# Graph, mixer and expert layers: key/value tiles dealt over the edge chunks, carry transposes moved, residual sums on ScalarE

## What was changed

The front keeps five key/value tiles; the rest is dealt over twelve places of a chunk: before each of the four groups of fill scans, after the products, the logits, the maxima and the weights, before each later group of state scans, and at the end. For that the two scan loops are written out, without a loop register. Within a key/value tile the scaling of the tile before now comes ahead of the tile's own reduction (and on ScalarE its root ahead of the square). TensorE turns the carry after two of the five early gradients, the carried rows after the third. `acc + xn2`, before a GpSimd addition of two tensors, is now `acc * (1 + rstd) - mean * rstd` on ScalarE, one instruction a tile.

```diff
-KV_FIRST = 12
-BACKGROUND = [(0, 1, 1, 1, 1, 1), (3, 1, 1, 1, 1, 1), (1, 0, 1, 1, 1, 2), (5, 1, 1, 1, 1, 1), (5, 1, 1, 1, 1, 1), (0,) * 6]
-GELUS = [(0,) * 6, (0,) * 6, (5, 3, 0, 0, 0, 4), (4, 0, 0, 0, 0, 4), (0,) * 6, (0,) * 6]
+KV_FIRST = 5
+STEPS = 12
+STEP_FILL, STEP_PRODUCT, STEP_LOGIT, STEP_MAX, STEP_WEIGHT, STEP_SCAN, STEP_END = 0, 4, 5, 6, 7, 8, 11
+BACKGROUND = [(0, 1, 1, 1, 0, 1, 1, 1, 1, 1, 1, 1),
+              (0, 1, 1, 1, 0, 1, 1, 1, 1, 1, 1, 1),
+              (1, 0, 0, 0, 0, 1, 1, 1, 1, 1, 0, 0),
+              (2, 1, 1, 1, 0, 1, 1, 1, 1, 1, 0, 0),
+              (2, 2, 2, 2, 0, 1, 1, 0, 0, 0, 0, 0),
+              (0,) * 12]
...
             for q in QUADS:
-                pool.wait_ge(xn2_ready, q[-1] + 1)
-                ts = slice(q[0], q[-1] + 1)
-                gp.tensor_tensor(acc[:, ts, :], acc[:, ts, :], xn2[:, ts, :], ALU.add).then_inc(acc_step, 1)
...
             def square_tile(t):
+                if t >= 1:
+                    kv_root(t - 1)
                 act.wait_ge(kv_done, t + 1)
...
-                if t >= 1:
-                    kv_root(t - 1)
...
+            act.wait_ge(sums_ready, 1)
+            for t in range(T):
+                sc.activation(acc[:, t, :], acc[:, t, :], ACT.Identity, scale=rstd[:, t, :], bias=mv[:, t, 0:1]).then_inc(acc_step, 1)
...
-            pe.wait_ge(state_ready, C)
-            for q in range(2, 5):
-                grad_xn(q)
-
             pe.wait_ge(cat_ready, 1)
             for n in range(3):
                 last = tr(bank[0][0:KR + K, n * 128:n * 128 + Q], cat[:, n, :], ident[:, :])
             last.then_inc(cat_turned, 1)
+            grad_xn(2)
             pe.wait_ge(car_ready, 1)
             for n in range(2):
                 last = tr(bank[6][0:Q, n * 128:n * 128 + KR + K], rows[:, 2 + n, 0:Q], ident[0:KR + K, 0:KR + K])
             last.then_inc(car_turned, 1)
+            for q in range(3, 5):
+                grad_xn(q)
...
             def kv_tile(t):
+                if t >= 1:
+                    kv_scale(t - 1)
                 dve.wait_ge(sq_ready, t + 1)
...
-                if t >= 1:
-                    kv_scale(t - 1)
...
-                with dve.Fori(0, K) as k:
+                for k in range(K):
+                    background(c, STEP_FILL + k)
                     for r in range(R):
...
-                with dve.Fori(0, K) as k:
+                for k in range(K):
+                    if k:
+                        background(c, STEP_SCAN + k - 1)
...
+            dve.wait_ge(xn2_ready, T)
+            link(v.scalar_tensor_tensor(mv[:, :, 0:1], mv[:, :, 0:1], -1.0, rstd[:], ALU.mult, ALU.mult))
+            v.tensor_scalar(rstd[:], rstd[:], 1.0, None, ALU.add).then_inc(sums_ready, 1)
```

More of the change, by code:

```diff
@@ L48 @@
 HCH = EP // HCE
-KV_FIRST = 12
-BACKGROUND = [(0, 1, 1, 1, 1, 1), (3, 1, 1, 1, 1, 1), (1, 0, 1, 1, 1, 2), (5, 1, 1, 1, 1, 1), (5, 1, 1, 1, 1, 1), (0,) * 6]
-GELUS = [(0,) * 6, (0,) * 6, (5, 3, 0, 0, 0, 4), (4, 0, 0, 0, 0, 4), (0,) * 6, (0,) * 6]
+KV_FIRST = 5
+STEPS = 12
+STEP_FILL, STEP_PRODUCT, STEP_LOGIT, STEP_MAX, STEP_WEIGHT, STEP_SCAN, STEP_END = 0, 4, 5, 6, 7, 8, 11
+BACKGROUND = [(0, 1, 1, 1, 0, 1, 1, 1, 1, 1, 1, 1),
[4 rows of a table added]
+              (0,) * 12]
+GELUS = [(0,) * 12, (0,) * 12,
+         (8, 0, 0, 0, 0, 0, 0, 0, 4, 0, 0, 0),
+         (0, 4, 0, 0, 0, 0, 0, 0, 4, 0, 0, 0),
+         (0,) * 12, (0,) * 12]
 SCATTER_COL = 62
@@ L338, in build @@
         grad_added = sem("grad_added")
-        factors_ready = sem("factors_ready")
+        factors_ready, sums_ready = sem("factors_ready"), sem("sums_ready")
         relu_done = sem("relu_done")
@@ L468, in _ @@
             for g in range(G):
-                sp.wait_ge(acc_step, NQ + (g + 1) * GT * TOP)
+                sp.wait_ge(acc_step, T + (g + 1) * GT * TOP)
                 for a, b in PARTS:
@@ L542, in _ @@
                                       in_offset=bass.IndirectOffsetOnAxis(ap=end_row[:, t:t + 1], axis=0)).then_inc(agg_in[t // 4], 16)
-            for q in QUADS:
-                pool.wait_ge(xn2_ready, q[-1] + 1)
-                ts = slice(q[0], q[-1] + 1)
-                gp.tensor_tensor(acc[:, ts, :], acc[:, ts, :], xn2[:, ts, :], ALU.add).then_inc(acc_step, 1)
             for n in range(M // PIECE):
@@ L699, in _ @@
             for c in range(C):
-                act_background(c, 0)
+                for step in range(STEP_FILL, STEP_PRODUCT):
+                    act_background(c, step)
                 copy_pieces(c)
-                act_background(c, 1)
-                act_background(c, 2)
+                for step in range(STEP_PRODUCT, STEP_MAX):
+                    act_background(c, step)
                 edge_exps(c)
-                act_background(c, 3)
-                act_background(c, 4)
-                act_background(c, 5)
+                for step in range(STEP_MAX, STEPS):
+                    act_background(c, step)
             for n in range(4):
@@ L1301, in fill_rows @@
                 n, cs = FILL_AT[c + 1] - FILL_AT[c], slice(FILL_AT[c], FILL_AT[c + 1])
-                with dve.Fori(0, K) as k:
+                for k in range(K):
+                    background(c, STEP_FILL + k)
                     for r in range(R):
-                        col = zd[:, 0:n, bass.ds(k * R + r, 1)].rearrange("p j a -> p (j a)")
-                        last = v.tensor_tensor_scan(col, same_psum[:, cs], col, init[:, bass.ds(k * R + r, 1)], ALU.mult, ALU.add)
+                        f = k * R + r
+                        col = zd[:, 0:n, f:f + 1].rearrange("p j a -> p (j a)")
+                        last = v.tensor_tensor_scan(col, same_psum[:, cs], col, init[:, f:f + 1], ALU.mult, ALU.add)
                     last.then_inc(fill_done, 1)
@@ L1315, in edge_chunk @@
                 lo_ = we_ = logit[:, :, 0:n].rearrange("p k j -> p j k")
-                background(c, 0)
                 dve.wait_ge(zs_in[c], 16 * n)
@@ L1322, in edge_chunk @@
                                     st[:, o - z0:o - z0 + w, 0:KR], ALU.mult).then_inc(zd_used, 1)
-                background(c, 1)
+                background(c, STEP_PRODUCT)
                 dve.wait_ge(zd_used, PIECE_AT[c + 1])
                 v.tensor_reduce(lo_, z.rearrange("p j (k r) -> p j k r", r=R), AX.X, ALU.add).then_inc(zd_free, 1)
-                background(c, 2)
+                background(c, STEP_LOGIT)
                 dve.wait_ge(zd_free, c + 1)
@@ L1339, in edge_chunk @@
                 v.tensor_tensor(dm_, dm_, forget[:, cs, :].to_broadcast([Q, n, K]), ALU.add).then_inc(exp_in, 1)
-                background(c, 3)
+                background(c, STEP_MAX)
                 dve.wait_ge(exp_done, 2 * c + 2)
@@ L1344, in edge_chunk @@
                 link(v.tensor_tensor(z4, z4, we_.rearrange("p j (k a) -> p j k a", a=1).to_broadcast([Q, n, K, R]), ALU.mult))
-                background(c, 4)
+                background(c, STEP_WEIGHT)
                 def state_scan(col, fac, init):
                     return v.tensor_tensor_scan(col, fac, col, init, ALU.mult, ALU.add)
-                with dve.Fori(0, K) as k:
-                    fac = rescale[:, bass.ds(k, 1), 0:n].rearrange("p a j -> p (a j)")
+                for k in range(K):
+                    if k:
+                        background(c, STEP_SCAN + k - 1)
+                    fac = rescale[:, k, 0:n]
                     for r in range(R + 1):
                         f = k * R + r if r < R else k + KR
-                        last = state_scan(st[:, :, bass.ds(f, 1)].rearrange("p j a -> p (j a)"), fac,
-                                          0.0 if c == 0 else s_last[:, bass.ds(f, 1)])
+                        last = state_scan(st[:, :, f:f + 1].rearrange("p j a -> p (j a)"), fac,
+                                          0.0 if c == 0 else s_last[:, f:f + 1])
                     last.then_inc(scan_done, 1)
@@ L1358, in edge_chunk @@
                 dve.wait_ge(state_ready, c + 1)
-                background(c, 5)
+                background(c, STEP_END)
             dve.wait_ge(bias_in, 48)
@@ L1587, in _ @@
                 for k, top in enumerate((c1, c2)):
-                    dve.wait_ge(acc_step, NQ + (g * TOP + k) * GT)
+                    dve.wait_ge(acc_step, T + (g * TOP + k) * GT)
                     for u in range(GT):
```

## The program it belongs to

```python
xn = layernorm(x)
# graph part: K=4 heads of R=16, segments are the edges of one destination
ZU = einsum('nd,kdr->knr', xn, U)
logits = (ZU[:, src] * ZU[:, dst]).sum(-1) / sqrt(R)
alpha = exp(logits - seg_max[:, dst]); alpha = alpha / (seg_sum[:, dst] + 1e-16)
agg = segment_sum(alpha[..., None] * ZU[:, src], dst)
Z_half = 0.5 * xn + 0.5 * einsum('k,knr,kdr->nd', softmax(head_w), agg, U)
residual = Z_half - (Z_half @ Dmat.T) @ Dmat
gnn = relu(Z_half + 0.5 * (residual @ Dmat) - 0.05)
# mixer: q, k, v = split(xn @ w_qkv + b_qkv); k, v normalised per head
kv = einsum('bhnd,bhne->bhde', k, v) / N
mix = gelu((q @ kv + xn) @ w1 + b1) @ w2 + b2 + xn
x = x + gnn + mix
# experts: two of eight per token
t = layernorm(x)
x = x + t + sum_e combine[:, e] * (gelu(t @ w1[e] + b1[e]) @ w2[e] + b2[e])
```

## Where the time went without the edit

| engine | busy us | share of the span |
|---|---|---|
| TensorE (PE) | 541.5 | 57% |
| VectorE (DVE) | 624.4 | 65% |
| GpSimd (POOL) | 590.3 | 62% |
| ScalarE (ACT) | 190.3 | 20% |

### Its profile

The page is one execution under the profiler, slowest core; times in us unless marked ns, Lnnn a source line. Parts: engine busy times, 40 slices in busy tenths (PEclk is TensorE's granted clock), DMA queues, the critical chain, the costliest instruction groups (busy, mean ns, idle before and its releaser), DMA issues.

```text
span 954.8 us, 9658 instructions
## 1 busy us (share of the span) xinstructions
PE 541.5 (57%) x2319; PEld 374.8 (39%) x2320; DVE 624.4 (65%) x1661; ACT 190.3 (20%) x435; POOL 590.3 (62%) x614
## 2 busy tenths in 40 slices
PE   1936766897262663266426716242994288888810
PEld 1936642444031332133213303131774176666610
DVE  3699963225989589925994997972786923333326
ACT  1405001010320130004104102000332143333300
POOL 1067777777775777777777777504831657777710
PEclk9955555555565565555857555556875589999965
DMA  6189111311144141412341441210180023223368
GB/s 155 28 301 385 35 25 31 136 26 26 26 142 149 27 141 27 156 26 66 102 157 26 136 156 26 65 81 16 38 315 28 11 79 97 92 96 97 100 154 256
DMA packets 45888, 96.36 MB, mean 101 GB/s; under 512 B 16739, under 2 KB 30110, under 8 KB 44449
## 3 DMA queue, kind: packets, MB, share of 16 engines
q1 hardware_dynamic: 21135, 64.65, 19.5%
q0 software_dynamic: 20384, 29.24, 12.3%
q10 hardware_dynamic: 4338, 2.12, 0.9%
HBM read 52.56 MB, written 44.36 MB: 102 GB/s over the span
## 4 chain that ended last, share of the span: by engine, by line
DVE 42%; PE 24%; issue 12%; POOL 8%; DMA 5%; ACT 4%; DVEq 2%; ACTq 2%; SPq 1%; POOLq 0%
DVE edge_buf L1348 8%; DVE zd_buf L1305 6%; PE bank L881 6%; POOL expert_rows L570 5%; POOL xn_grad L558 3%; DVE edge_buf L1344 3%; DVE edge_buf L1137 3%; DVE zd_buf L1137 3%; DMA xT<-expert_rows 3%; DVE bank L1325 2%; PE bank L912 2%; PE bank L938 2%; DVE zd_buf L1321 2%; PE bank L799 2%; PE bank L970 2%
## 5 line engine op out<-in xcount | busy, mean ns | idle before, releaser
L503 POOL DMA_INDIRECT edge_buf<-zu_table,src_i x416 | 393.2, 945 | 134.0 <-issue 126.5
L881 PE MATMUL bank<-wkv,xT 128*125 128x512 f32 x100 | 92.7, 1081 | 76.4 <-DVE hbuf L1239 75.3
L924 PE MATMUL bank<-w_sb,hbuf 128*125 128x256 f32 x100 | 46.0, 607 | 70.2 <-DVE acc L1256 70.2
L1348 DVE TENSOR_TENSOR_SCAN edge_buf<-bank,s_last,edge_buf x340 | 85.0, 333 | 1.1 <-issue 0.7
L1554 DVE TENSOR_TENSOR zd_buf<-bank,hbuf 128x256 f32<-128x256 f32 x56 | 23.8, 425 | 79.6 <-PE bank L1044 79.6
L570 POOL DMA_INDIRECT expert_rows<-zd_buf,out_row x56 | 56.9, 1016 | 25.2 <-issue 14.9
L1305 DVE TENSOR_TENSOR_SCAN zd_buf<-bank,z_last,zd_buf 128x84 f32 (+1 forms) x256 | 72.4, 367 | 0.0
L881 PEld LDWEIGHTS bank<-wkv,xT 128*125 128x125 f32 x100 | 28.4, 314 | 104.8 <-DVE hbuf L1239 77.7
L558 POOL DMA_INDIRECT xn_grad<-xn_table,in_row x56 | 54.8, 978 | 21.3 <-issue 16.1
L1245 DVE TENSOR_REDUCE ss<-hbuf 125x16 f32<-125x512 f32 x25 | 17.1, 685 | 73.8 <-ACT hbuf L673 73.6
L1034 PE MATMUL bank<-wq,wkv 128*128 128x128 f32 x448 | 62.1, 283 | 0.0
(11 more groups left out here) (341 smaller groups left out, 1102.2 us busy)
## 6 DMA issues: line engine op xcount, KB each, us to landing
zd_rows<-hbuf SPq DMA_DIRECT2D x1, 13312.0 KB, 48.2
edge_states<-edge_buf SPq DMA_DIRECT2D x4, 3024.0 KB, 9.5
zd_buf<-zd_rows SPq DMA_DIRECT2D x4, 2688.0 KB, 9.4
edge_buf<-zu_table,src_i POOLq DMA_INDIRECT x416, 2.4
edge_buf<-expert_rows SPq DMA_DIRECT2D x4, 1120.0 KB
acc<-in_x SPq DMA_DIRECT2D x5, 560.0 KB
xn_table<-edge_buf SPq DMA_DIRECT2D x5, 560.0 KB
out<-acc SPq DMA_DIRECT2D x5, 560.0 KB
```

Source lines behind the costliest of these rows:

```text
L503: gp.indirect_dma_start(out=slot[c % 2][:, j, 0:KR], out_offset=None, in_=zu_dram, in_offset=bass.IndirectOffsetOnAxis(ap=src_i[:, AT[c] + ...
L881: mm(bank[t % 2][0:P, :], xT[:, c, t * P:(t + 1) * P], wkv[:, c, :], start=c == 0, stop=False)
L924: mm(y_psum, hT[:, g % 2, m, u * P:(u + 1) * P], w2_sb[:, m, :], start=m == 0, stop=False)
L1348: return v.tensor_tensor_scan(col, fac, col, init, ALU.mult, ALU.add)
```

## Timing with the edit

Faster: a run takes 1.3% less time than it did.

The changed kernel takes 940.34 us (median of four runs, 938.54 to 941.21) against 953.74 us before (947.75 to 956.06): a ratio of 0.9868, with a 95% interval of 0.9828 to 0.9909. The profiled execution took 938.54 us, with a span of 936.3 us.

The account below looks back on a forecast made before the run. The kernel looks bound by VectorE, but in the edge stage GpSimd's gathers were taken to set the pace. Gains of 7.2 + 2 + 5.5 + 1, about 16 us off 953.9, gave 938 us, range 931 to 946.

Parts of the forecast that it names:

- GpSimd's gathers set the pace: Edge stage: gathers run back to back at 1.25 us until 612.97, with one gap of 7.50 us, and limit the kernel.
- over 20 us: First chunk on VectorE: although it now holds ten tiles, it ends over 20 us sooner, before 296.
- 7.2 us for the gap: GpSimd's wait for the store of the first chunk's states closes, and all later gathers come 7.2 us earlier.
- An estimated 2 us: Fifth chunk: fewer mixer tiles behind its products and scans without loop registers give 2 us more.
- feared loss by unrolled scans: 136 scans behind the fifth chunk's last gather: 0.15 us more on each would be 20 us, and the time 958 us.
- Some 5.5 us for the carry: Carry: with transposes ahead of TensorE's 8.22 us of early gradients, VectorE's idle 7.90 us shrinks, leaving a 5.5 us gain.
- the next limit: Carry, once transposes come first: the row GpSimd fetches at 642.77, landing about 2.4 us later, limits next.
- About 1 us: Residual sums moved from GpSimd to a ScalarE idle there: VectorE gains about 1 us.

## Looking back

### Why the prediction was right

The prediction was 938 us in a range of 931 to 946, and the kernel took 940.34 us, against 953.74 us before. The main cause of the gain is not that VectorE does less, but that three waits on the path went: a gap of 7.50 us in GpSimd's gathers (6.6 us of the 18.5 us between the two profiles), the carry's wait behind early gradients (5.6 us), and VectorE's standstill beside GpSimd's additions (2 to 3 us). The first counts because VectorE's own work, which had run level with the gathers, got shorter along with it.

**"GpSimd's gathers set the pace" was right for the changed kernel; before, they tied with VectorE.** Before, GpSimd waited 7.50 us for the first chunk's slot; after, its 416 gathers run without a gap and take 552.95 us in place of 559.52. With a gap of 15.17 us put in by hand, while VectorE's start and work stayed as changed, the kernel took 954.86 us, a ratio to before of 1.0012: a delay on GpSimd alone takes the whole gain away. With twelve tiles in front again in the new order, VectorE's first chunk started 16 us later but there was no gap, and the kernel took 940.50 us. So in the changed kernel a still earlier VectorE has no worth in itself. As changed, VectorE ends the first chunk 46 us sooner than before, where over 20 us were forecast, and then waits 82.7 us for gathered rows.

What the prediction passed over is that, before, ScalarE's copy released the fourth chunk's products, 0.8 us after their rows would have allowed them, and the fifth chunk's followed mixer tiles, 0.1 us after. That they started as the rows landed could not tell which of the two set the pace, and the chain that ended last held no instruction of GpSimd from 150 to 640 us. By these rows gathers that came sooner would alone have saved hardly 1 us. VectorE and ScalarE had to get ahead as well, and the change did that too, by fewer tiles in front and by new places for the mixer tiles. With the front and the order within a tile put back and the mixer tiles left in their new places, VectorE waited 32.53 us for the fourth chunk's rows, so this dealing was room enough there. No run combines the old places of the mixer tiles with gathers without a gap; whether the shorter front would have sufficed by itself is not shown.

**"7.2 us for the gap" was 6.6 us in the profiles, and perhaps less in the typical run.** The gathers' start moved by 7.2 us, of which 0.6 us were lost to single longer gathers on the way. With twelve key/value tiles in front and the old order within a tile again (gap 9.43 us in the profile) the median was 944.14 us, only some 4.7 us above the changed kernel by the ratios, give or take 5 us. What the rows suggest: the time from GpSimd's first gather to VectorE's first key/value tile differs from execution to execution. It was 101.5 us in three profiles, both that show the 7.5 and 9.4 us gaps among them, and 95.4 to 99.1 us in the five others; the shorter it is, the sooner VectorE frees the slot as GpSimd sees it, and the smaller the gap would be. No profile shows a small gap, so this is argued and not shown.

**"An estimated 2 us" behind the last gather was 2.2 us.** Of this, three mixer tiles that moved ahead of the fifth chunk's products are about 1.0 us, at 0.33 us each. The last chunk's 68 state scans took 12.2 us in the loop and 11.1 us written out. The feared loss by unrolled scans was the other way round; for the 56-column scans of the fifth chunk there was no difference, 15.4 us in both. This is read from the two traces; no run undoes it alone.

**"Some 5.5 us for the carry" was 5.6 us.** The write-back of the carried row left 15.82 us after the last chunk's end before and 10.25 us after; with only the gradients put back ahead of the transposes, 15.67 us. As forecast the fetched row is the next limit: VectorE waits 1.34 us for it. What was freed stops there.

**"About 1 us" for the sums was too small; it was 2 to 3 us.** This is the term that was mis-sized. The prediction looked at GpSimd's additions as work that nobody waits for. But VectorE stands beside them: before, a VectorE instruction of 0.17 us took 3.58 us. With the sums put back on GpSimd the stretch from the first sums to the last normalised tile took 56.70 us, against 53.16 us in the changed kernel and 52.92 to 54.40 us in all profiles with the sums on ScalarE. These went with TensorE's granted clock, 53 us at 0.82 and 54.3 us at 0.78; set against a like clock, the additions cost an estimated 3 us at 0.80 with the sums put back, and 2 us at 0.77 in the profile before.

**The sum.** 15.7 us were forecast (rounded to 16), the profiles show 18.5 us and the medians 13.4 us, with an interval of 8.7 to 16.4 us by the ratio. The agreement with the forecast is thus partly luck: the gap seems to have counted for less than its profile, and the sums for more than estimated. The parts undone singly lose 4.7, 3.8 and 2.6 us by their ratios; with the 2.2 us behind the last gather, seen in the traces alone, that is 13.3 us. As each of the three has an uncertainty of some 5 us, that this meets the 13.4 us proves little; the sizes of the parts rest on the traces.

### What to carry to other kernels

When one engine issues a long row of transfers back to back, look for the gaps in that row first: where nothing else runs level with it, a microsecond there is a microsecond of the kernel, while the busiest engine may have tens of microseconds of slack that its busy share hides. Check what released each consumer of the transfers, too: where it was another engine's work, that has to get out of the way as well before closing a gap pays. Close the gap by the cheapest means; here, with the mixer tiles in their new places, either half of a two-part rearrangement was enough. And on a path of short dependent steps, order the transposes that someone waits for ahead of work that merely could start early, and keep GpSimd's additions out of a stretch in which VectorE sets the pace.

### What the runs showed of the hardware

While GpSimd added two tensors, VectorE stood. In the profile before:

```profile
688.03 4.67 POOL L547 TENSOR_TENSOR acc<-acc,edge_buf 125x1024 f32<-125x1024 f32 x2
```

```profile
689.15 3.58 DVE L1438 TENSOR_SCALAR mv<-mv 125x4 f32<-125x4 f32 x1
```

The VectorE instruction handles four numbers a partition. It began 1.12 us into the first of two additions and ended at 692.73, with the second one's end at 692.70: it waited for both. It has one tensor as input. The Trainium skill, on its page "SBUF — State Buffer" under "Who interferes with whom", says that VectorE and GpSimd share one pair of SBUF ports, that one holds it for a whole instruction while the other is blocked, and that a VectorE instruction with two SBUF inputs contends with GpSimd's reads. The rows agree: VectorE's additions of two SBUF tensors, 0.69 us elsewhere, took 1.84 us beside GpSimd. That sentence on two inputs does not cover the 3.58 us row, which agrees with the first two. The changed kernel still has such a place: in the routing, where GpSimd multiplies, the same comparison on VectorE takes 0.74 us the first time, ahead of GpSimd's first multiplication, and 1.66 to 1.67 us the next four, each begun during one.

The new order within a key/value tile more than halved the tile's time in front, and two things came together in it, the overlap and TensorE's clock. With the old order, in the kernel before, a tile came every 6.88 us, at a granted clock of 0.50 (1.2 GHz) from 176 to 229 us; TensorE was busy for 48.2 of these 53 us, and its matmuls of 512 columns took 1.09 us on average. With twelve overlapped tiles in front TensorE was busy without a break from 163 to 191 us, the granted clock was 1.00 (2.4 GHz) there, the same matmuls took 0.61 us on average, and a tile came every 3.16 us. The kernel's time shows nothing of it: with the old order put back in the changed kernel it took 939.94 us, as GpSimd's gathers were the limit.
